# Token gathers into separate tiles joined by VectorE, with loads, norms and the order of work remade

### Which function is being tuned?

```python
# token stage: order-4 context lookup, one 1024-wide row for each of the 4 last tokens
logits = b
for k in range(4):
    logits = logits + Wt[k][x[..., k]]
h = logits
# tower: DIM 128, DFF 512, 4 layers
def tower(x):
    h = einsum('blv,dv->bld', x, Win) + bin
    for L in range(4):
        y = silu(layernorm(h, ln1_w, ln1_b))
        h = h + sconv(y, phz, lc) * sc_lin            # complex recurrence along the sequence
        y = layernorm(h, ln2_w, ln2_b)
        h = h + silu(y @ W1.T + b1) @ W2.T + b2
    return layernorm(h, lnl_w, lnl_b) @ Wout.T + bout
h = h + tower(_layernorm(h))
# dense layer with 16 rank-16 updates, on the normed h
z = _layernorm(h)
h = h + z @ W.T + bias + sum_e coeffs[e] * scales[e] * (z @ A[e].T) @ Bf[e].T
```

### What does the change do?

The first sequence's tiles get each of their four gathers in a place of its own: the first still adds to the filled tile, the other three are plain copies, into G, DZ and two spare tiles of G; VectorE adds the three with an item called join. The second sequence's tiles get two chains of two gathers: one adds twice to the filled tile, the other copies and then adds, and VectorE joins the two. The order of the gathers goes tile by tile in the first sequence. The loads of Wout and its bias go behind those of the dense weights and Win, and W1's load waits for the join of tile 1. The sum of squares is one matmul with an adding VectorE instruction instead of a matmul for each column. The output bias is added by VectorE instead of a matmul. The streams are cut finer (the fixed start is gone), and TURNS is a new string.

```diff
...
-TURNS = ("RWGWWFHGGHGFGGGFGFFGGFFGFFFWFWGHGGHGFFFFFFFFFGFFFWFFFGFAWFFGFWWFGFFAAGARGAG..AW.ARAG.GA.AGBA..AWAGAR"
-         ".G..G.BA.AB.BBAB...ABBA.B.BABA.BAABB...BBBA.BA.B.AA.B.B.A.BBAB.AABAA.AB..BBABABAB.ABB.BA.ABA.B.AA.BA"
-         "BABAB.AB.A.A.BA.B.B.BAABABA.A.BA.BA.BBA..BA.BAB.ABABAAABABA..B.A.BB.A.B.BBB..B.BB....B")
+TURNS = ("LRLLRRRLRHNLRGGGLNLHLRGLRFFFGHNGNGNNFGGffJWGfGGOFfFfFWfFJGFGHfGfWGFJAfOFJWfFOWWGGWHOHfGWFfFOGFHGfFWO"
+         "WfHGfGfAGAAG.AARAAA.G.JGWARA..AGG.BGGJ.ARB...AB.BWBAJ...GA..BB.J.BABA.BB.ABABBAA.B..BABABB.AB..B.AAB"
+         "BBAA..AB..AAB.ABA.ABABBAB.ABB.BA.ABABA..AB.ABBAA.AB.BABA.BBA..B..AAB.AA.BABAB.A..BBAA.B.AA.BABA.BAAB"
+         "BBABA...BA.BA.B.BB.B..B.B.B..B")
 def streams():
...
         got.append(("end_out", TPS * s + TPS - 1))
         return [[i] for i in got]
-    gathers = lambda s, q: [("gather", t, q) for t in range(TPS * s, TPS * s + TPS)]
-    fills = lambda s: [("fill", t) for t in range(TPS * s, TPS * s + TPS)]
-    squares = lambda g: [("square", g, k) for k in range(NSUMS[g])]
-    doubling = [("doubling", n) for n in range(SEQ.bit_length() - 1)]
-    wsq = squares(DENSE)
-    start = [("angle_start",), ("mix",)] + fills(0) + gathers(0, 0) + squares(LB) + [("angles",), ("sum", LB)] + squares(LA) + doubling[0:2]
-    start += [("scale", LB), ("sum", LA)] + doubling[2:3] + [("scale", LA), ("halves", LB)] + wsq[:1] + doubling[3:4]
-    start += [("halves", LA)] + doubling[4:5] + wsq[1:] + [("mixed",), ("sum", DENSE)]
+    fills = [[("fill", t)] for t in range(TILES)]
+    squares = lambda g: [[("square", g, k)] for k in range(NSUMS[g])]
+    turned = [[("angle_start",)], [("angles",)]] + [[("doubling", n)] for n in range(SEQ.bit_length() - 1)]
+    lora = squares(LB) + squares(LA) + [[("sum", LB)], [("scale", LB)], [("halves", LB)], [("sum", LA)], [("scale", LA)], [("halves", LA)]]
+    norm = squares(DENSE) + [[("sum", DENSE)], [("scale", DENSE)]]
+    last = [[("mix",)], [("mixed",)]] + squares(WOUT) + [[("sum", WOUT)], [("scale", WOUT)], [("halves", WOUT)]]
+    wide = squares(WIN) + [[("sum", WIN)], [("scale", WIN)], [("halves", WIN)]]
+    wide += [[("bias1",)]] + squares(W1) + [[("sum", W1)], [("scale", W1)], [("halves", W1)]]
     folds = [(v, n) for n in range(2) for v in range(VC)]
-    fold = [[("fold",) + vn] for vn in folds[:2]] + [[("scale", DENSE)]]
-    for n, vn in enumerate(folds):
-        fold += [[("fold",) + nxt] for nxt in folds[n + 2:n + 3]] + [[("fold_halves",) + vn]]
-    weights = [squares(WIN), [("sum", WIN)], [("scale", WIN), ("halves", WIN)], squares(WOUT), [("sum", WOUT)], [("scale", WOUT), ("halves", WOUT)]]
-    weights += [[("bias1",)], squares(W1), [("sum", W1)], [("scale", W1)], [("halves", W1)]]
+    add = [[("fold",) + vn] for vn in folds]
+    halve = [[("fold_halves",) + vn] for vn in folds]
     dense = lambda t: [[("dense", t, n, part)] for n in range(2) for part in range(PARTS)]
     side = [i for t in range(TPS) for i in dense(t)]
     side += [[("centred",), ("wout_turned",)], [("dw", 0), ("square", DW, 0)], [("dw", 1), ("square", DW, 1)],
              [("sum", DW), ("scale", DW), ("halves", DW)]]
     side += [i for t in range(TPS, TILES) for i in dense(t)]
-    rows = [[i] for i in fills(1)]
-    rest = [[("gather", TPS * s + t, q)] for s in range(SEQS)
-            for q, t in sorted(((q, t) for q in range(1 - s, ORDER) for t in range(TPS)), key=lambda x: 5 * x[0] + 2 * x[1])]
-    return start, {"F": fold, "W": weights, "R": [[i] for i in doubling[5:]], "H": rows, "G": rest, "A": tokens(0) + tower(0),
-                   "B": tokens(1) + tower(1), ".": side}
+    early = [[("gather", t, q)] for t in range(TPS) for q in range(ORDER)]
+    late = [[("gather", t, q)] for t0 in (TPS, TPS + 2) for q in (0, 2, 1, 3) for t in (t0, t0 + 1)]
+    joins = [[("join", t)] for t in range(TILES)]
+    return {"L": lora, "N": norm, "O": last, "F": add, "f": halve, "W": wide, "R": turned, "H": fills, "G": early + late,
+            "J": joins, "A": tokens(0) + tower(0), "B": tokens(1) + tower(1), ".": side}
 def schedule():
-    out, left = streams()
+    out, left = [], streams()
     for c in TURNS:
         out += left[c].pop(0)
     assert not any(left.values())
...
 _ORDER = {item: n for n, item in enumerate(SCHEDULE)}
 assert all(_ORDER["sum", g] < _ORDER["h_start", 1] for g in (WIN, W1, WOUT))
-assert all(_ORDER["fill", t] < _ORDER["conv", 0, 0] for t in range(TILES))
-assert _ORDER["mixed",] < _ORDER["norm", 0, 0]
+assert all(_ORDER["fill", t] < _ORDER["turn", 0, 0] for t in range(TILES))
+assert _ORDER["mixed",] < _ORDER["stats", 0, 0]
+assert all(_ORDER["tok_low", t] < _ORDER["dense", t, 0, 0] for t in range(TILES))
+def landings(t):
+    return [[0], [1], [2], [3]] if t < TPS else [[0, 1], [2, 3]]
+JOINS = [sum(len(landings(u)) - 1 for u in range(t)) for t in range(TILES + 1)]
 FOLD_BANKS = ("D0", "D1", "F0", "F1")
...
         f2s, root, rinv, wsc, iws, wds = (S(56 + NSQ + 7 * n, 7) for n in range(6))
         lw, lws, w1s, wmean, iab = S(120, KC), S(122, KC), S(124), S(128, 2), S(130, 1)
         wst = S(132, 12)
+        f2p = S(144, 4)
         def pcol(name, n=0, w=1):
             return par[:, PCOLS[name][0] + n:PCOLS[name][0] + n + w]
...
         s_sqs, s_pow, s_scale, s_hi, s_lo = (sems(n, 7) for n in ("squares_summed", "powers", "scales", "weight_high", "weight_low"))
         s_fill = sem("rows_filled")
         s_g = sems("gathered", TILES)
+        s_gb = sems("gathered_apart", TILES)
+        s_join = sem("joined")
+        s_wof = sem("wof_made")
         t_st, t_mv, t_ve, t_rs, t_nb, t_sd, t_z, t_zh = (sems("tok_" + n, SEQS) for n in (
             "stats", "meanvar", "vareps", "rstd", "shift", "std", "z", "z_high"))
         t_ds = sem("dense_scale")
...
             for v in range(VC - len(FOLD_BANKS), VC):
                 eng.wait_ge(free[banks(("fold", v, n))[0]], NTH[("fold", v, n)][0] + 1)
+        def landing(t, k):
+            return (G[:, t, :], DZ[:, t + 1, :], G[:, TPS + 2 * (t % 2), :], G[:, TPS + 2 * (t % 2) + 1, :])[k]
+        def joined(eng, t):
+            eng.wait_ge(s_join, JOINS[t + 1])
         end_items = [i for i in SCHEDULE if i[0] == "end_out"]
         end_nth = {i[1]: n for n, i in enumerate(end_items)}
...
             sp.dma_start(tokb_row, tok_b.partition_broadcast(P)).then_inc(i_tokb, 16)
             sp.dma_start(lb_f, lora_bt).then_inc(i_lb, 16)
             sp.dma_start(la_f, lora_a).then_inc(i_la, 16)
-            sp.dma_start(wout_f[:, :], woutt).then_inc(i_wo, 16)
-            sp.dma_start(bout_row, bout).then_inc(i_bout, 16)
             for v in range(0, VC, 2):
                 sp.dma_start(Wbuf[:, v:v + 2, :], ffn_wt[:, v:v + 2, :]).then_inc(i_w[v // 2], 16)
             sp.dma_start(win_f[:, :], win_t).then_inc(i_win, 16)
-            sp.wait_ge(s_g[0], 16)
+            sp.dma_start(bout_row, bout).then_inc(i_bout, 16)
+            sp.dma_start(wout_f[:, :], woutt).then_inc(i_wo, 16)
             sp.dma_start(bin_row[:, :], bin_.partition_broadcast(P)).then_inc(i_bin, 16)
-            sp.wait_ge(s_g[0], 64)
+            joined(sp, 1)
             sp.dma_start(w1f, w1t).then_inc(i_w1, 16)
             sp.dma_start(w2[:, :, :, :], w2t).then_inc(i_w2, 16)
             sp.dma_start(b2r[:, :, :], b2.partition_broadcast(P)).then_inc(i_b2, 16)
...
                 if kind == "gather":
                     t, q = item[1:]
+                    lands = landings(t)
+                    k = next(k for k, c in enumerate(lands) if q in c)
+                    place, sem_ = landing(t, k), (s_gb if k else s_g)[t]
+                    nth_in = lands[k].index(q)
                     if q == 0:
                         pool.wait_ge(s_fill, t + 1)
-                    else:
-                        pool.wait_ge(s_g[t], 16 * q)
-                    g.indirect_dma_start(G[:, t, :], None, tables[q],
+                    elif nth_in:
+                        pool.wait_ge(sem_, 16 * nth_in)
+                    elif t >= TPS:
+                        pool.wait_ge(s_lo[LA], 1)
+                        pool.wait_ge(s_lo[LB], KC)
+                    elif k > 1 and t > 1:
+                        joined(pool, t - 2)
+                    g.indirect_dma_start(place, None, tables[q],
                                          bass.IndirectOffsetOnAxis(ap=idx_sb[:, t, q:q + 1].bitcast(u32), axis=0),
-                                         compute_op=ALU.add).then_inc(s_g[t], 16)
+                                         compute_op=ALU.add if q == 0 or nth_in else ALU.bypass).then_inc(sem_, 16)
                 elif kind == "sum":
                     n = item[1]
                     pool.wait_ge(s_sqs[n], 1)
...
                 if kind == "fill":
                     if item[1] == 0:
                         act.wait_ge(i_tokb, 16)
+                    if item[1] == TPS:
+                        joined(act, TPS - 2)
+                        joined(act, TPS - 1)
```

(35 more changed lines are left out.)

### Where does the old version spend its time?

One profiled execution on the slowest core, in us unless ns is written; L12 is line 12 of the kernel. 1 busy time (PEld: TensorE's weight loads), 2 busy tenths in 40 slices (PEclk: granted clock), 3 DMA queues, 4 the chain that ended last, 5 costly groups with the idle time before them and its releaser, 6 DMA issues.

```text
span 342.7 us, 4224 instructions; the slowest of 8 cores (336.4 to 342.7 us)
## 1 busy us (share of the span) xinstructions
PE 263.3 (77%) x1414; PEld 153.0 (45%) x1414; DVE 237.0 (69%) x606; ACT 136.6 (40%) x214; POOL 153.4 (45%) x203
## 2 busy tenths in 40 slices
PE   0190378908688689799786996999889988999993
PEld 0120223308365356466544672575537644744341
DVE  4186177760587198954985489586985697799994
ACT  1965447234355827254151371355234523111000
POOL 2710186651699268222480343226333523861660
PEclk9999998975669989989996998999999999889889
DMA  7999369999999936000000010000000000113023
GB/s 141 321 305 304 107 118 189 210 266 273 201 186 179 188 65 117 7 2 2 0 0 2 0 62 3 0 0 2 0 0 2 0 1 3 61 61 122 23 101 123
DMA packets 8087, 32.10 MB, mean 94 GB/s; under 512 B 1153, under 2 KB 1281, under 8 KB 7042
## 3 DMA queue, kind: packets, MB, share of 16 engines
q0 software_dynamic: 4608, 16.78, 26.5%
q1 hardware_dynamic: 3458, 15.06, 12.5%
HBM read 27.64 MB, written 4.19 MB: 93 GB/s over the span
## 4 chain that ended last, share of the span: by engine, by line
PE 35%; DVE 23%; DMA 21%; POOL 10%; ACT 5%; issue 3%; SPq 2%; DVEq 0%; POOLq 0%; ACTq 0%
DMA G<-table,idx_sb 12%; DMA Wbuf<-ffn_wt 9%; POOL G L387 6%; PE D L594 5%; PE D L596 5%; PE D L595 5%; PE HB L723 4%; DVE cwB L1018 3%; PE F L594 2%; PE F L595 2%; PE F L596 2%; DVE cwA L1018 2%; DVE cwB L1020 2%; DVE cwA L1020 2%; DVE cwB L1023 2%
## 5 line engine op out<-in xcount | busy, mean ns | idle before, releaser
L387 POOL DMA_INDIRECT G<-table,idx_sb x32 | 51.5, 1609 | 27.6 <-DMA G<-table,idx_sb 17.4
L594 PE MATMUL D<-Wbuf,DZ 128*128 128x512 f16 x128 | 49.9, 390 | 0.0
L595 PE MATMUL D<-Wbuf,DZ 128*128 128x512 f16 x128 | 49.5, 387 | 0.0
L596 PE MATMUL D<-Wbuf,DZ 128*128 128x512 f16 x128 | 49.5, 387 | 0.0
L551 ACT ACTIVATE DZ<-D,tds 128x512 f32<-128x512 f32 x16 | 11.0, 686 | 62.1 <-PE D L596 62.1
L632 PE MATMUL ZB<-sm,ones 128*128 128x1 f32 x30 | 5.7, 297 | 30.5 <-ACT DZ L451 30.0
L433 POOL TENSOR_TENSOR la<-G,wof 128x1024 f32<-128x1024 f32 x8 | 19.3, 2408 | 18.3 <-DVE G L1032 17.6
L407 POOL TENSOR_TENSOR vrA<-mvA,eps_t 128x4 f32<-128x4 f32 x9 | 1.9, 216 | 48.6 <-DVE mvA L990 48.6
L579 ACT ACTIVATE fgB<-F,b1p,sm 128x512 f32<-128x512 f32 x16 | 12.0, 776 | 24.8 <-PE F L596 24.8
L632 PEld LDWEIGHTS ZB<-sm,ones 128*128 128x128 f32 x30 | 5.7, 261 | 32.7 <-ACT DZ L451 16.3
L596 PEld LDWEIGHTS D<-Wbuf,DZ 128*128 128x128 f16 x128 | 12.7, 100 | 16.0 <-issue 2.8
(11 more groups left out here) (274 smaller groups left out, 732.7 us busy)
## 6 DMA issues: line engine op xcount, KB each, us to landing
Wbuf<-ffn_wt SPq DMA_DIRECT2D x4, 1024.0 KB, 23.6
out<-DZ SPq DMA_DIRECT2D x8, 512.0 KB, 2.6
DZ<-lora_bt SPq DMA_DIRECT2D x1, 1024.0 KB, 9.2
DZ<-lora_a SPq DMA_DIRECT2D x1, 1024.0 KB, 12.0
fgB<-w1t SPq DMA_DIRECT2D x1, 1024.0 KB, 9.7
w<-w2t SPq DMA_DIRECT2D x1, 1024.0 KB, 15.3
cwA<-tok_b SPq DMA_DIRECT2D x1, 512.0 KB, 7.2
wofc<-woutt SPq DMA_DIRECT2D x1, 512.0 KB, 13.1
```

Source lines behind the costliest of these rows:

```text
L387: g.indirect_dma_start(G[:, t, :], None, tables[q], bass.IndirectOffsetOnAxis(ap=idx_sb[:, t, q:q + 1].bitcast(u32), axis=0), compute_op=A ...
L594: mm(dst, wh, ah, start=start, stop=False)
L595: mm(dst, wh, al, start=False, stop=False)
L596: return mm(dst, wl, ah, start=False, stop=stop)
```

### How long did it take before?

| what | value |
|---|---|
| median of the runs | 343.76 us |
| the profiled execution: its own time, span of its slowest core | 344.48 us, 342.7 us |
| cores' spans | 336.4 to 342.7 us |
| granted TensorE clock of the cores | 0.913 to 0.927 |
| TensorE busy, weight loads | 263.3 us (77%), 153.0 us (45%) |
| VectorE busy | 237.0 us (69%) |
| ScalarE busy | 136.6 us (40%) |
| GpSimd busy | 153.4 us (45%) |
| DMA queue of the gathers | 4608 packets, 16.78 MB, 26.5% of 16 engines' span |
| DMA queue of the other transfers | 3458 packets, 15.06 MB, 12.5% |

### What did the forecast say?

Up to about 120 us the kernel was taken to wait for gathers, then TensorE to be nearly full. 343.8 less 17.8 us of VectorE waits plus 5 us of joins gave 331 us, range 321 to 344.

### What happened to the run time?

The kernel now needs 5.4% less time.

The changed kernel takes 325.26 us, the median of 10 runs, against 343.83 us for the kernel before in the same comparison. The ratio is 0.9458, with a 95% interval of 0.9422 to 0.9494, or 18.6 us less.

The account below looks back on a forecast made before the run.

Parts of the forecast that it names:

- the failed step: Behind the gathers, towers and dense matmuls keep TensorE nearly full; the change only moves this part's start, no size given.
- The sum of the front part: Ahead of the towers: 17.8 us of VectorE waits removed, less about 5 us of joins that push the chain.
- Both named waits: VectorE's waits on the path to tower A: 9.9 us for the W1 bias product, 7.9 for B's first tile.
- The joins: 16 on VectorE, about 1.3 us each, 21 us; A's twelve largely in idle time, B's four cost 5 us.
- The DMA time: Ahead of sequence B's last tile: 1.3 us less for each of 16 plain gathers, 21 us less DMA work.
- GpSimd's waits: In the gather chains: GpSimd loses most of its 17.4 us of waits between links.
- The idle time at 30 to 40 us: The idle time for the dense weights stays, as their transfers are no shorter.
- The other side: At A's start: folds, not gathers, set it; waits only move, VectorE's list slips 6 us net, 350 us; slower 0.14.

### Why was the prediction right in its front part and 6 us short?

The forecast was 331 us; 325.3 was measured. Its sum comes out for the part ahead of the towers, in part by luck, and it left out a second cause behind them. "Start" of a tower is VectorE's first instruction that makes its h; the starts and stretches are medians of the eight cores.

**The main cause.** Three of four gathers of sequence A and one of four of B became plain copies instead of adds into the tile. With the new list kept, but every gather an add in one chain of four again, the chains staggered over the tiles, no joins, and W1's load behind tile 0's gathers as before, the kernel took 3.3% more than the changed one (ratio to the kernel before 0.977 against 0.9458), about 11 of the 18.6 us. It is the cheaper gather that pays, and freedom from waiting is not needed for it: in that same chained kernel, plain copies in place of 24 of the 32 adds, with the waits of each gather for the one before it kept and the sums left out, brought the ratio to 0.9415 and the start of tower A from 116.2 to 105.4 us. That kernel has more copies than the changed one (24 against 16) and no joins, so it shows the cause and not its exact share. A copy is cheaper for the DMA engines and for GpSimd, which issues it; which of the two pays is not separated. Freedom from waiting added little to the start of A: with the joins' adds left out of the changed kernel, which has as many copies in sequence A and no chains there, A starts at 104.6 us.

**The second cause, the failed step.** The prediction said that the change "acts on the first part and moves the start of the second", so that the stretch behind B's start keeps its length. It shrank from 186.8 to 178.8 us. The change also reorders the two towers and the dense matmuls against one another:

| kernel, medians of eight cores, us | order of the towers | B's start | from there to the median end |
|---|---|---|---|
| before | old | 153.4 | 186.8 |
| changed, old order of the towers | old | 140.7 | 186.0 |
| before, new order of the towers | new | 152.6 | 179.3 |
| changed, all gathers adds in one chain | new | 150.6 | 179.0 |
| changed, chained plain copies | new | 138.2 | 179.4 |
| changed, joins without adds | new | 137.1 | 178.5 |
| changed | new | 142.0 | 178.8 |

The length of the stretch follows the order and not the start: with the new order it is 178.5 to 179.4 us over 15 us of different starts. Core by core, the changed kernel with the old order scatters more, 181.4 to 187.4 us (median 184.1), but each of its cores lies above every core of the changed kernel (177.9 to 180.7). By timed ratios, the old order in the changed kernel costs 7.6 us, and the new order in the kernel before gains 5.8. TensorE was not as full as the prediction took it to be. In the kernel before it waited for VectorE in this stretch, on core 2:

```profile
PE HB L589 <- DVE cwB L1026: 7.1, 4, 3.4
PE F L594 <- DVE fzB L767: 5.2, 2, 3.1
```

In the kernel before with the new order alone, the first of these is halved and the second is no longer among the longest:

```profile
PE HB L589 <- DVE cwB L1026: 3.8, 2, 2.0
```

In the changed kernel with the old order both are there again:

```profile
PE HB L616 <- DVE cwB L1065: 6.6, 4, 3.4
PE F L621 <- DVE fzB L790: 5.2, 2, 3.1
```

In one place where TensorE idled in the kernel before, its clock fell as well: at 200 to 210 us of core 2 it was busy for 6.63 of 10 us, at a granted clock of 0.67, a part of it at 1.2 and not 2.4 GHz. Not every idle stretch lowers it: at 170 to 180 us it was busy for 7.10 us, at 1.00. In the changed kernel no ten microseconds of core 2 between 150 and 280 fall below 1.00. These are the rows of the kernel before, then one of the changed kernel:

```profile
170.00:180.00 10.00, 7.10 (x36) 3.40 (x34) 8.71 (x18) 3.96 (x8) 6.62 (x8) 1.00 0.00 0
...
200.00:210.00 10.00, 6.63 (x26) 3.53 (x25) 8.88 (x25) 1.20 (x3) 4.51 (x8) 0.67 0.00 1
```

```profile
200.00:210.00 10.00, 9.08 (x53) 5.38 (x51) 8.35 (x17) 4.06 (x8) 2.50 (x3) 1.00 0.01 2
```

The page "TensorE: Matmul & The Clock Gate" of the Trainium skill, section "What's actually happening", says that the slower clock is the default and activity lifts it. The rows at 200 to 210 us, 0.67 with 6.63 us busy and 1.00 with 9.08, agree. What the clock alone is worth here was not measured.

**The sum of the front part.** The prediction took 17.8 us of VectorE's waits away and gave 5 back for the joins, 12.8 us in all. A's start moved by 13.1 us, B's by 11.4. Both named waits are gone: the one for the W1 bias product, and the one for B's first tile. But with every gather an add in a chain, W1's load behind tile 0's gathers and the same new list, A starts 6.4 us earlier than before although VectorE still waited 10.2 us for the bias product and 12.1 for gathers (core 2). The join of tile 3 waits anew for its gathers (4.4 us on core 2, 6.5 on core 4). And chained plain copies start A at 105.4 us although the bias wait is still 8.2 us on core 2 (10.3 on core 4); the wait for gathers there is 5.1. So the total came out right in part by luck, since the earlier dense weights, told below, were not in it, and the two waits are not two independent prices; they are where VectorE happened to be when it had to wait. What the new place of W1's load is worth by itself was not tried.

**The joins.** The forecast of 1.3 us for one is 1.22 measured, 19.5 for sixteen. The 5 us that they were to cost were confirmed in size: without the adds the kernel took 5.1 us less. Their place was wrong, so that the match is luck in part. The prediction let A's twelve joins fall into idle time and charged B's four; but A's start already gains the whole 4.9 us without them, and B's start no more than that. VectorE, with both the folds and the joins, is busy for 9.64 of 10 us at 40 to 50 us of the changed kernel, so there was little idle time for A's joins to fall into.

**The DMA time.** The forecast was 21 us less for sixteen plain gathers; measured are 19.1 (90.8 to 71.7). With 2.84 us for an add, a copy takes 1.64 us, against the 1.5 that the prediction estimated. With the joins' adds left out, the same gathers took 73.6 us, so the figure is good to about 2 us in the whole.

**GpSimd's waits.** The prediction took away most of the 17.4 us of waits from link to link (17.9 on core 2). They did go, to 1.3 us on core 2. In their place stand 9.7 us on core 2 (11.8 on core 4) in which the first gather of B waits for the fill of tile 4, which waits for the join of tile 3, since A's copies use B's tiles. Not all of it need be owed to the shared tiles: with every gather an add in one chain, where that fill waits for no join, GpSimd still waited 9.1 us for fills (core 2). On core 4 of the changed kernel the DMA engines stand at a share of 0.11 from 70 to 80 us.

**The idle time at 30 to 40 us.** The prediction let it stay, "as their transfers are no shorter". It went, and this is the second step that failed: the transfers are as large, but they came sooner. On core 2 the last of the four loads landed at 29.0 instead of 36.5 us. In the changed kernel Wout's load stands behind them, and the first gather is issued at 17.2 us instead of 8.5; which of the two made room was not tried. The last squares of the dense weights start at 28.9 instead of 36.4 us, and the first fold adds at 31.3 instead of 47.2. Of those 15.9 us, 7.7 are left at the last fold. What the folds' earlier start is worth stays open, since holding three folds back moved the first by only 2.6 us.

**The other side.** The strongest way to a slower kernel was that the folds, not the gathers, set A's start. It did not come about: plain copies in place of adds in the chained kernel moved A's start by 10.8 us with the list of the folds unchanged.

### What carries over to other kernels?

An accumulating gather can cost more than the add that it saves elsewhere, where DMA is full and VectorE has room. Here a copy saved 1.0 to 1.2 us of DMA time and 0.6 us of GpSimd's, and the add in its place took 1.22 us of VectorE, of which a quarter lay on the path (5.1 of 19.5 us). So compare the DMA time of adds and copies with the joins' share on the path, and take that share from the stage in which they run. When a diff replaces the whole order of work, each stage behind the one that the change is named for has to be priced as well, even if its instructions are the same. The length from a milestone to the end, compared over several kernels, tells quickly in which stage a new order pays.

### What did the runs show of the hardware?

In these kernels an indirect gather of 128 rows of 4 KB took 2.84 us of full DMA time as an add into SBUF (32 adds in 90.8 us), and by the runs' totals 1.64 us as a copy (16 adds and 16 copies in 71.7 us) or 1.82 us (8 adds and 24 copies in 66.3 us). It is not only the transfer that is cheaper: the issuing instruction held GpSimd for a median of 0.99 us instead of 1.56, where 24 of 32 adds were made copies. The page "DMA: Bandwidth & Descriptors" of the Trainium skill, section "Rules for kernel authors", says of an accumulating DMA that it "reads its destination and writes it later". The dearer transfer agrees with that; no run here shows the read by itself.
